# GpSimd's lead in table supertiles grows step by step, in both edge layers

## The chip, the cores and the metric

One core of one Trainium2 chip runs the whole program. The metric is device time in microseconds (us), the median over runs of the same kernel.

## The reference, cut to what matters

A graph with 6,250 nodes and 206,250 edges, sorted by destination, goes through four message-passing layers, each behind a layer norm and a ReLU. The first and third are graph convolutions. The change touches the second (eight edge types) and the fourth (ninety relations):

```python
# second layer ("typed")
A = edge_emb[edge_type].reshape(-1, MSG_DIM, HID_DIM)
h_src = features[edge_src]
msg = jnp.einsum('emh,eh->em', A, h_src)
m = jax.ops.segment_sum(msg, edge_dst, num_segments=n_nodes)   # then a GRU step on m
# fourth layer ("relation")
h_src = h[src]
e = jnp.concatenate([h_src @ Ws.T, he @ Ws.T, h[dst] @ Ws.T], axis=1) @ Wa.T
msg = jnp.einsum('ei,eio->eo', h_src, W_rel[rel_type]) * e
h_out = jax.ops.segment_sum(msg, dst, num_segments=n_nodes)
```

Both gather a row per edge, turn it by a matrix chosen by the edge's type, and sum by destination.

## The kernel before

The edges are cut into 202 supertiles of 1,024 edges (eight tiles of 128, `SUP = 8`). In both edge layers a supertile is done in one of two ways.

- **By matmul.** VectorE compares the keys of the edges with the row numbers (`make_hot`), TensorE multiplies that one-hot matrix with the node table held in SBUF (`gather`), ScalarE takes the result out of PSUM (`sel`), TensorE folds it (`fold_rows`), ScalarE keeps the rows (`keep_rows`, tile `G`), and VectorE and TensorE make the messages and sum them.
- **By table.** A table of every node under every type lies in HBM. GpSimd fetches one row per edge from it by eight indirect DMAs of 128 rows (`fetch_rows` in the typed layer, `fetch_table_rows` in the relation layer). TensorE only has to sum them (`row_sums`, `add_up`).

In the typed layer (`typed_layer`) 122 supertiles go by matmul and 80 by table, two table supertiles to three iterations. In the relation layer (`relation_layer`) the first 11 are "plain" ones, whose 16-number rows GpSimd fetches while the table of 90 relations is still being made; 95 go by matmul and 96 by table, nearly always one table supertile per iteration. (The program's list of iterations there has 106 entries: the 11 plain ones, then 95 by matmul.)

The loop over iterations is written by hand and unrolled; each engine takes its instructions in program order and waits on semaphores. `after[i]` lists the table supertiles `g` whose fetch stands in iteration `i`. The sums of a typed supertile `g` are made three iterations after its place in that list, those of a relation supertile two iterations after. GpSimd's queue holds nothing else here but these fetches, so it can run ahead of the other engines as far as its waits allow. Those waits are only for free row buffers: `rows` has `RG = 8` of them in the typed layer, and `table_rows` has `RT = 12` in the relation layer, of which the last six are the buffers of the plain rows and have to be free of those (`slot_free`). `a_tok` is the semaphore value that says that the sums of a supertile are made and its buffer is free; `gat[i, h]` says that half `h` of the gather of iteration `i` is done.

Lines of the kernel that the rows below name: L1814 and L2205 issue the indirect DMAs (typed, relation), L1833 and L1837 are the typed gather (`ps_g`; L1833 has four matmuls per iteration), L2239 the relation gather (28 matmuls per iteration), L1844 and L2245 are `sel`, L1862 and L2262 `keep_rows`, L1888 the typed sums by type, L1909 the message matmul that frees a typed buffer, L2326 `add_up`.

Of the kernel before, what the change touches and what calls it, by code (L numbers as in the profile page):

```python
# [55 lines left out]
HALVES = 2  # L56
# [9 lines left out]
XC = R90 * RC  # L66
LEAD1, DIRECT1, ROWS_AHEAD = 3, 80, 12
PLAIN, LEAD, DIRECT = 11, 2, 96
SPLIT_FROM = 4
FIRST_TILES = 12  # L70
BEYOND = 1 << 20
# [50 lines left out]
def program(nc, t, wcols, out):  # L122
# [1157 lines left out]
    def layers_fast(h_tok):  # L1280
# [418 lines left out]
        def typed_layer(x_spread, HT):  # L1699
# [7 lines left out]
            RG = 8  # L1707
# [95 lines left out]
                rows8 = last_dram[2 * PK[i]:2 * PK[i] + 2].rearrange("h r e -> (h r) e").rearrange("r (q e) -> r q e", q=1)  # L1803
                keys_tok[i] = k_in[b].by(sp.dma_start(klast[b][:, :], rows8.to_broadcast([8, LASTK, HE])), 16)

            def fetch_rows(g):
                b, k = g % RG, GK[g]
                if g == 0:
                    pool.wait_ge(*index_ready)
                    pool.wait_ge(s_tab.sem, s_tab.n)  # L1810
                if g >= RG:
                    pool.wait_ge(*a_tok[g - RG])
                for j in range(SUP):
                    r_tok_[g] = r_in[b].by(pool.indirect_dma_start(  # L1814
                        rows[b][:, j, :], None, t1_dram, bass.IndirectOffsetOnAxis(ap=idxA[:, k * SUP + j:k * SUP + j + 1], axis=0)), 16)
# [160 lines left out]
            for i in range(n + 3):  # L1976
                if i + 2 < n:
                    load_keys(i + 2)
                if i == n:
                    sp.wait_ge(*hot_tok[n - 1])  # L1980
                    sp.wait_ge(*gat[n - 1, HALVES - 1])
                    load_place(RING, passes.order[::-1][RING])
                if i < n:
                    for g in after[i]:
                        fetch_rows(g)
                if 1 <= i <= n:
                    fold_rows(i - 1)
                if i >= 2 and i - 2 < n:
                    for g in after[i - 2]:
                        make_dst(g)  # L1990
                if i + 1 < n:
                    make_hot(i + 1)
                if i < n:
                    gather(i)
                if i == n:
                    keep_rows(n - 1)
                if 1 <= i <= n:
                    make_typed(i - 1)
                if i >= 2:
                    sum_types(i - 2)  # L2000
                if 2 <= i <= n + 1:
                    keep_types(i - 2)
                if i >= 3:
                    keep_sums(PK[i - 3], m_tok[i - 3], i - 3)
                    store_sums(PK[i - 3], i - 3)
                    for g in after[i - 3][-1:]:
                        keep_sums(GK[g], a_tok[g])
                        store_sums(GK[g])
# [48 lines left out]
        def relation_layer(x_spread, terms, wx, w_ready):  # L2057
# [133 lines left out]
                    r_tok_[r] = r_in[RT - RG + b].by(pool.indirect_dma_start(  # L2191
                        rows[b][:, j, 0:F], None, h_dram, bass.IndirectOffsetOnAxis(ap=srcA[:, r * SUP + j:r * SUP + j + 1], axis=0)), 16)

            def fetch_table_rows(g):
                b, k = g % RT, GK[g]
                if g == 0:
                    pool.wait_ge(*index_ready)
                    for m in range(NT - ST, NT):
                        pool.wait_ge(*stored_tok[m])
                if g >= RT:  # L2200
                    pool.wait_ge(*a_tok[GK[g - RT]])
                elif g >= RT - RG:
                    pool.wait_ge(*slot_free[max(r for r in range(PLAIN) if r % RG == g - (RT - RG))])
                for j in range(SUP):
                    rt_tok[g] = r_in[b].by(pool.indirect_dma_start(  # L2205
                        table_rows[b][:, j, 0:RC], None, t3_dram, bass.IndirectOffsetOnAxis(ap=idxA[:, k * SUP + j:k * SUP + j + 1], axis=0)), 16)
# [146 lines left out]
            for i in range(n + 2):  # L2353
# [2 lines left out]
                    load_edges(i + 1)  # L2356
                if i < n:
                    for g in after[i]:
                        fetch_table_rows(g)
                ahead = 1 if 1 <= i < PLAIN else len(tiles)  # L2360
                for m in tiles[:ahead]:
                    table_tile(m)
# [174 lines left out]
```

## Time and profile before

| | us |
|---|---|
| median of 3 runs | 4372.08 |
| lowest and highest | 4343.05, 4379.72 |
| the profiled execution, its own time | 4370.99 |
| span in the profile, first to last instruction | 4367.2 |
| around the span (4370.99 - 4367.2) | 3.8 |
| typed loop, first to last gather | 1455.3 to 2641.2 |
| relation loop, first table fetch to last gather | 2944.9 to 4334.8 |

Engines are called PE (TensorE matmul), PEld (its weight loads), DVE (VectorE), ACT (ScalarE), POOL (GpSimd) and SP (SyncE). The profile gives each engine's busy time and the time in which it sat idle before an instruction, with what ended that idle time. "issue" means that nothing the profile shows was waited for, "remote" that the releaser was not identified. The clock granted to TensorE is given as a share of full speed: 1.00 is 2.4 GHz and 0.50 is 1.2 GHz; a stretch between has some of each.

### The profile page before, as it was taken

What the parts mean: (1) busy time and instruction counts of PE and PEld (TensorE: products, weight loads), DVE (VectorE), ACT (ScalarE), POOL (GpSimd) and SP (SyncE); (2) the same over time, 40 slices, a digit from 0 to 9 for tenths busy, and PEclk for the clock granted to TensorE, in tenths of its full rate; (3) what the DMA queues carried; (4) which work ended last, traced back from release to release, by engine and by line L of the source; (5) the groups of instructions that cost most, each with busy time, mean ns of one, the idle gap of its engine ahead of it and who ended that gap; (6) DMA issues with size and microseconds to landing.
All of it is one profiled execution on the core that took longest, in us unless ns stands there. A gap on an engine that the chain in (4) does not pass through costs nothing. (4 is left out here: it accounts for less than half of the span.)

```text
span 4367.2 us, 77744 instructions
## 1 busy us (share of the span) xinstructions
PE 3648.1 (84%) x28548; PEld 2129.1 (49%) x28548; DVE 2700.5 (62%) x6415; ACT 1311.5 (30%) x2874; POOL 1902.9 (44%) x1856
## 2 busy tenths in 40 slices
PE   6787879999998378888888886672699989998998
PEld 4565645544554134444444443341455555555555
DVE  8999952332212265666666675442677777777777
ACT  7899920011000022333233231240122222221222
POOL 1000007820000536766667650267366666666650
PEclk8999989998998688988899897765788888888888
DMA  5444468653356312222222225871122212222221
GB/s 148 83 82 82 76 272 294 232 209 132 152 232 258 89 39 45 51 50 49 46 51 51 49 52 165 303 257 21 34 46 44 44 39 44 46 45 41 44 43 40
DMA packets 471195, 445.62 MB, mean 102 GB/s; under 512 B 357553, under 2 KB 406609, under 8 KB 459675
## 3 DMA queue, kind: packets, MB, share of 16 engines
q1 hardware_dynamic: 389178, 391.82, 29.1%
q0 software_dynamic: 55216, 38.70, 6.0%
q10 hardware_dynamic: 26417, 10.05, 0.9%
q8 instruction: 232, 3.80, 0.4%
q14 instruction: 152, 1.25, 0.1%
HBM read 346.18 MB, written 95.85 MB: 101 GB/s over the span
## 5 line engine op out<-in xcount | busy, mean ns | idle before, releaser
L1814 POOL DMA_INDIRECT rows<-typed_table,ring x640 | 758.9, 1186 | 393.3 <-PE ps_x L1909 195.4
L2239 PE MATMUL l_ps_g<-ring,h_part 128*128 128x512 f16 x2660 | 651.7, 406 | 85.9 <-issue 76.5
L1408 PE MATMUL L_ps<-ring,L_T 128*128 128x448 fp8e4 (+1 forms) x4606 | 668.2, 383 | 43.0 <-DMA ring<-adj 38.9
L1875 DVE TENSOR_TENSOR dinvB<-G,tyh 128x1024 f16<-128x1024 f16 x244 | 288.3, 1223 | 404.1 <-ACT G L1862 323.9
L2205 POOL DMA_INDIRECT ring<-typed_table,l_idxA x384 | 397.3, 1035 | 283.6 <-PE l_ps_x L2326 174.8
L1408 PEld LDWEIGHTS L_ps<-ring,L_T 128*128 128x128 f16 (+1 forms) x4606 | 326.5, 104 | 370.1 <-issue 57.9
L2205 POOL DMA_INDIRECT l_rows<-typed_table,l_idxA x384 | 392.8, 1023 | 228.1 <-PE l_ps_x L2326 123.6
L2245 ACT ACTIVATE l_sel<-l_ps_g 128x512 f16<-128x512 f32 x380 | 226.5, 597 | 866.5 <-PE l_ps_g L2239 424.3
L2239 PEld LDWEIGHTS l_ps_g<-ring,h_part 128*128 128x128 f16 x2660 | 276.5, 104 | 430.9 <-issue 165.1
L620 PE MATMUL cells<-keys,lows 128*128 128x147 f16 (+5 forms) x2744 | 373.2, 283 | 118.1 <-DVE keys L581 104.1
L2220 DVE TENSOR_SCALAR ring<-l_krow,W 128x1024 f16<-128x1024 f16 x570 | 234.9, 481 | 328.8 <-remote 215.0
L2274 PE MATMUL l_ps_w<-rel,l_tyh 90*128 90x256 bf16 x2544 | 394.6, 326 | 16.2 <-issue 7.8
L620 PEld LDWEIGHTS cells<-keys,lows 128*128 128x128 f16 x2744 | 286.6, 141 | 202.0 <-DVE keys L581 171.6
L1837 PE MATMUL ps_g<-ring_fifth,h_part 128*128 128x512 f16 x1464 | 363.9, 408 | 15.7 <-issue 15.6
L581 DVE TENSOR_SCALAR keys<-build_or_wx,offset 128x441 f16<-128x441 f16 (+3 forms) x1438 | 366.3, 329 | 0.0
L1420 DVE SCALAR_TENSOR_TENSOR L_Y<-L_ps,L_scale,dinvB 128x448 f32<-128x448 f32 x84 | 57.4, 684 | 493.1 <-PE L_ps L1408 492.7
L1837 PE MATMUL ps_g<-dinvB,h_part 128*128 128x512 f16 x1464 | 357.7, 405 | 0.7 <-issue 0.5
L698 ACT ACTIVATE ring<-cells 128x784 fp8e4<-128x784 f32 x392 | 324.5, 829 | 25.0 <-PE cells L620 24.8
L2274 PEld LDWEIGHTS l_ps_w<-rel,l_tyh 90*128 90x128 bf16 x2544 | 285.9, 115 | 94.3 <-issue 21.4
L1844 ACT ACTIVATE sel<-ps_g 128x512 f16<-128x512 f32 x488 | 262.9, 598 | 160.2 <-PE ps_g L1837 121.4
L2302 DVE TENSOR_TENSOR ring<-l_ps_w,l_G 128x512 f32<-128x512 f32 x380 | 258.2, 682 | 33.4 <-remote 29.5
L2294 DVE TENSOR_REDUCE l_msg<-ring 128x32 f32<-128x512 f32 x424 | 277.5, 675 | 0.0
(369 smaller groups left out, 4430.8 us busy)
## 6 DMA issues: line engine op xcount, KB each, us to landing
ring<-adj SPq DMA_DIRECT2D x67, 2744.0 KB, 10.9
adj<-ring SPq DMA_DIRECT2D x14, 2744.0 KB, 9.1
typed_table<-ring SPq DMA_DIRECT2D x49, 765.0 KB
ring_fifth<-src_div_mod_rows SPq DMA_DIRECT2D x122, 256.0 KB
l_krow<-src_div_mod_rows SPq DMA_DIRECT2D x95, 256.0 KB
l_trow<-type_row SPq DMA_DIRECT2D x106, 180.0 KB
attr<-in_he POOLq DMA_DIRECT2D x25, 512.0 KB, 6.6
klast<-last_keys SPq DMA_DIRECT2D x81, 128.0 KB
```

The lines of the kernel that those rows point to most:

```text
L581: ins = dve.tensor_scalar(keys[g % OB][:, j, 0:C], iotaC[:, 0:C], offset[g // BG % 2][:, g % BG, j:j + 1], HIT, ALU.is_equal, ALU.mult)
L620: ins = pe.matmul(to, lows[g // QG % 3][:, :, g % QG * KT + j], made[:, (a1 - a) * NT:(b1 - a) * NT], start=j == FIRST[h], stop=j == LAST[ ...
L698: act.activation(ring[c % RING][:, :, gl * GD:(gl + 1) * GD].rearrange("p k (h d) -> p k h d", h=2), cells[g % CB][:, :, 0:HD * NT].rearra ...
L1408: ins = pe.matmul(bank[at:at + rows, 0:CH], d["T"][q][:, k, 0:rows], ring[r][:, k, :], start=n < side, stop=n >= NT - side, tile_position= ...
L1814: r_tok_[g] = r_in[b].by(pool.indirect_dma_start(rows[b][:, j, :], None, t1_dram, bass.IndirectOffsetOnAxis(ap=idxA[:, k * SUP + j:k * SUP ...
L1837: ins = pe.matmul(ps_g[2 * h + p][:, 0:HE], parts[p][:, j, :], hot[b][:, j, h * HE:(h + 1) * HE], start=False, stop=j == GJ - 2)
L1844: selt[i, h] = c_sel.by(act.activation(sel[b][2 * h + p][:, :], ps_g[2 * h + p][:, 0:HE], ACT.Relu))
L1875: typed_tok[i] = c_typed.by(dve.tensor_tensor(typed[b][:, p, :, :, :], gp, ty, ALU.mult))
L2205: rt_tok[g] = r_in[b].by(pool.indirect_dma_start(table_rows[b][:, j, 0:RC], None, t3_dram, bass.IndirectOffsetOnAxis(ap=idxA[:, k * SUP + ...
L2239: ins = pe.matmul(ps_g[p][:, 0:HE], parts[p][:, j, :], hot[b][:, j, h * HE:(h + 1) * HE], start=j == 0, stop=j == GJ - 1)
L2274: ins = pe.matmul(ps_w[q][:, (j % 2) * 256:(j % 2 + 1) * 256], tyh[i % 3][:, j * P:(j + 1) * P], rel[:, p, :], start=p == 0, stop=p == 2)
L2294: return c_msg.by(dve.tensor_reduce(m[:, 2 * q:2 * q + 2, 0:F], prod[q], AX.X, ALU.add))
```

## The change

Before, the first 8 (typed) and 12 (relation) table supertiles have no wait for the sums, so GpSimd fetches them one after another. Now a number `lead` says how many supertiles GpSimd may be ahead of the sums: 3 for `g` up to 3, 4 for 4 to 7, and one more every four, until it reaches 8 at `g = 20` in the typed layer and 12 at `g = 36` in the relation layer. From there on the waits are as before. The first three supertiles, which have no sums to wait for, wait for the gather two iterations before theirs. Nothing is computed differently, and no instruction is added but waits.

```diff
+FIRST_LEAD = 4
@@ typed_layer
-            def fetch_rows(g):
+            def fetch_rows(g, i):
...
-                if g >= RG:
-                    pool.wait_ge(*a_tok[g - RG])
+                lead = min(RG, FIRST_LEAD + g // 4 - 1)
+                if g >= lead:
+                    pool.wait_ge(*a_tok[g - lead])
+                elif i >= 2:
+                    pool.wait_ge(*gat[i - 2, HALVES - 1])
@@ relation_layer
-            def fetch_table_rows(g):
+            def fetch_table_rows(g, i):
...
-                if g >= RT:
-                    pool.wait_ge(*a_tok[GK[g - RT]])
-                elif g >= RT - RG:
+                lead = min(RT, FIRST_LEAD + g // 4 - 1)
+                if g >= lead:
+                    pool.wait_ge(*a_tok[GK[g - lead]])
+                elif by_matmul[i - 2]:
+                    pool.wait_ge(*gat[i - 2, HALVES - 1])
+                if RT - RG <= g < RT:
                     pool.wait_ge(*slot_free[max(r for r in range(PLAIN) if r % RG == g - (RT - RG))])
```

GpSimd's queue at the start of the typed loop, before the change; each buffer `rows0` to `rows7` takes eight DMAs, and a wait stands in brackets:

```order
L1814 DMA rows0<-typed_table_8,ring0 128x16 [waits table_out,index_in]
L1814 DMA rows0<-typed_table_8,ring0 128x16 x7
L1814 DMA rows1<-typed_table_8,ring0 128x16 x8
L1814 DMA rows2<-typed_table_8,ring0 128x16 x8
L1814 DMA rows3<-typed_table_8,ring0 128x16 x8
L1814 DMA rows4<-typed_table_8,ring0 128x16 x8
L1814 DMA rows5<-typed_table_8,ring0 128x16 x8
L1814 DMA rows6<-typed_table_8,ring0 128x16 x8
L1814 DMA rows7<-typed_table_8,ring0 128x16 x8
L1814 DMA rows0<-typed_table_8,ring0 128x16 [waits pe_types_and_messages]
```

The same place after the change (the lines of the file have moved down by four there):

```order
L1818 DMA rows0<-typed_table_8,ring0 128x16 [waits pe_gathered,table_out,index_in]
L1818 DMA rows0<-typed_table_8,ring0 128x16 x7
L1818 DMA rows1<-typed_table_8,ring0 128x16 [waits pe_gathered]
L1818 DMA rows1<-typed_table_8,ring0 128x16 x7
L1818 DMA rows2<-typed_table_8,ring0 128x16 [waits pe_gathered]
L1818 DMA rows2<-typed_table_8,ring0 128x16 x7
L1818 DMA rows3<-typed_table_8,ring0 128x16 [waits pe_types_and_messages]
L1818 DMA rows3<-typed_table_8,ring0 128x16 x7
L1818 DMA rows4<-typed_table_8,ring0 128x16 [waits pe_types_and_messages]
L1818 DMA rows4<-typed_table_8,ring0 128x16 x7
```

64 DMAs with one wait ahead of them have become eight groups of eight with a wait ahead of each. The DMAs and their order are the same.

GpSimd's queue at the start of the relation loop's table fetches, before the change (`ring3` holds the first six of the twelve buffers, `l3_rows0` to `l3_rows5` are the other six):

```order
L2205 DMA ring3<-typed_table_90,l3_idxA 128x17 [waits l3_table_out3,l3_table_out4,l3_table_out2,l3_table_out5,l3_table_out1,l3_table_out6,l3_table_out0,l3_index_in]
L2205 DMA ring3<-typed_table_90,l3_idxA 128x17 x47
L2205 DMA l3_rows0<-typed_table_90,l3_idxA 128x17 [waits dve_products]
L2205 DMA l3_rows0<-typed_table_90,l3_idxA 128x17 x7
```

And after it, the second group of eight, the fourth, and the first into `l3_rows0`:

```order
L2212 DMA ring3<-typed_table_90,l3_idxA 128x17 [waits pe_gathered]
L2212 DMA ring3<-typed_table_90,l3_idxA 128x17 x7
L2212 DMA ring3<-typed_table_90,l3_idxA 128x17 [waits pe_summed]
L2212 DMA ring3<-typed_table_90,l3_idxA 128x17 x7
L2212 DMA l3_rows0<-typed_table_90,l3_idxA 128x17 [waits dve_products,pe_summed]
L2212 DMA l3_rows0<-typed_table_90,l3_idxA 128x17 x7
```

Here 96 DMAs whose only waits were for the table and for plain rows long used have become twelve groups of eight, each behind a gather or behind sums of TensorE.

## Rows read from the trace of the kernel before

**Rows 1.** The page: busy time by engine, and the span in 40 slices
```profile
PE 3648.1 (84%) x28548; PEld 2129.1 (49%) x28548; DVE 2700.5 (62%) x6415; ACT 1311.5 (30%) x2874; POOL 1902.9 (44%) x1856
...
PE   6787879999998378888888886672699989998998
```

**Rows 2.** Busy time of each engine (and instructions) in stretches of the typed loop
```profile
core 0: us, PE busy (x) PEld busy (x) DVE busy (x) ACT busy (x) POOL busy (x), PEclk, DMA share, GB/s
1488.00:1546.00 58.00, 8.03 (x25) 2.53 (x25) 0.00 (x0) 0.00 (x0) 37.74 (x40) 0.54 0.07 6
1588.00:2598.00 1010.00, 871.36 (x7812) 454.60 (x7812) 665.98 (x1255) 303.76 (x825) 695.46 (x575) 0.89 0.23 49
```

**Rows 3.** L1833 alone (PE, PEld), four matmuls to an iteration, in stretches
```profile
1455.00:1546.00 91.00, 1.62 (x12) 0.35 (x12) 0.61 0.12 23
1546.00:1588.00 42.00, 2.19 (x20) 0.51 (x20) 0.90 0.12 39
1588.00:2598.00 1010.00, 53.56 (x432) 12.44 (x432) 0.89 0.23 49
2598.00:2645.00 47.00, 2.37 (x24) 0.60 (x24) 0.99 0.18 46
```

**Rows 4.** Timeline of the typed loop's start: GpSimd, then ScalarE (start, duration)
```profile
1536.89 0.94 POOL L1814 DMA_INDIRECT rows<-typed_table,ring  x1 [0.30 <-issue]
1588.30 0.97 POOL L1814 DMA_INDIRECT rows<-typed_table,ring  x1 [50.47 <-PE ps_x L1909]
...
1546.77 0.38 ACT L1862 ACTIVATE G<-ps_x 128x256 f16<-128x256 f32 x1 [66.13 <-remote]
```

**Rows 5.** Busy time of each engine in stretches of the relation loop
```profile
2976.00:3077.00 101.00, 7.72 (x31) 2.86 (x30) 5.32 (x10) 1.79 (x3) 69.75 (x74) 0.54 0.09 7
3200.00:3500.00 300.00, 285.08 (x2277) 177.57 (x2276) 235.04 (x542) 68.30 (x158) 185.25 (x178) 0.89 0.24 45
```

**Rows 6.** L2239 alone (PE, PEld), 28 matmuls to an iteration, in stretches
```profile
2955.00:3086.00 131.00, 18.75 (x56) 6.48 (x57) 0.58 0.13 18
3086.00:3116.00 30.00, 20.62 (x84) 8.65 (x84) 0.93 0.14 35
3200.00:3500.00 300.00, 150.23 (x621) 64.51 (x620) 0.89 0.24 45
4255.00:4320.00 65.00, 36.56 (x167) 16.12 (x165) 1.00 0.14 33
```

**Rows 7.** Timeline of the relation burst: ScalarE, then GpSimd
```profile
3022.18 0.60 ACT L2245 ACTIVATE l_sel<-l_ps_g 128x512 f16<-128x512 f32 x1 [48.82 <-remote]
...
3067.06 0.94 POOL L2205 DMA_INDIRECT l_rows<-typed_table,l_idxA  x1 [0.30 <-issue]
3116.76 1.11 POOL L2205 DMA_INDIRECT ring<-typed_table,l_idxA  x1 [48.76 <-PE l_ps_x L2326]
```

**Rows 8.** Timeline around a run of 24 DMAs: GpSimd, then TensorE
```profile
1619.63 1.30 POOL L1814 DMA_INDIRECT rows<-typed_table,ring  x1 [7.89 <-PE ps_x L1909]
...
1654.63 0.94 POOL L1814 DMA_INDIRECT rows<-typed_table,ring  x1 [0.30 <-issue]
1659.59 2.00 POOL L1814 DMA_INDIRECT rows<-typed_table,ring  x1 [4.01 <-PE ps_x L1909]
...
1648.67 0.19 PE L1888 MATMUL ps_x<-dsth,dinvB 128*128 128x64 f16 x1 [0.43 <-issue]
```

**Rows 9.** Waits in 1588 to 2600: in total, times, longest
```profile
POOL rows L1814 <- PE ps_x L1909: 195.4, 34, 50.5
ACT G L1862 <- remote: 147.5, 15, 13.6
```

**Rows 10.** Timeline where GpSimd has short breaks: GpSimd, then ScalarE
```profile
1934.35 0.97 POOL L1814 DMA_INDIRECT rows<-typed_table,ring  x1 [6.07 <-PE ps_x L1909]
...
1985.34 1.34 POOL L1814 DMA_INDIRECT rows<-typed_table,ring  x1 [0.87 <-remote]
...
1990.87 0.38 ACT L1862 ACTIVATE G<-ps_x 128x256 f16<-128x256 f32 x1 [5.41 <-issue]
```

More of the change, by code:

```diff
@@ L1984, in typed_layer @@
                     for g in after[i]:
-                        fetch_rows(g)
+                        fetch_rows(g, i)
                 if 1 <= i <= n:
@@ L2358, in relation_layer @@
                     for g in after[i]:
-                        fetch_table_rows(g)
+                        fetch_table_rows(g, i)
                 ahead = 1 if 1 <= i < PLAIN else len(tiles)
```

## The prediction

> **What bounds the kernel now.** I read the page first. TensorE is busy 84% of the span, more than any other engine, but its row of 40 slices has two holes, a 3 in slice 14 and a 2 in slice 28 [rows 1]. These are the starts of the two edge loops. So I asked for busy time by stretch there, then for the timeline.
>
> In the typed loop, between 1488 and 1546, TensorE did 25 matmuls in 58 us, VectorE and ScalarE nothing, and GpSimd issued 40 indirect DMAs without a break [rows 2]. ScalarE waited 66.13 us for rows that TensorE had to fold, and went on at 1546.77, nine us after GpSimd's last DMA of the burst at 1536.89 [rows 4]. In the relation loop TensorE did 31 matmuls in the 101 us from 2976 to 3077, while GpSimd issued 74 DMAs [rows 5]; one wait of ScalarE for TensorE's gather took 48.82 us, and GpSimd's last DMA of the burst began at 3067.06 [rows 7]. The DMA engines were busy 7 and 9% in these stretches [rows 2, 5], so the transfers are not what is full. What the rows show is that TensorE and the signals it gives nearly stop while GpSimd issues on and on, and that they come back when it stops. I call this the stall. The cause inside the chip is not to be seen in them.
>
> It isn't only at the start. When GpSimd issues three supertiles without a break (24 DMAs, from 1619.63), TensorE falls into the same slow step at 1648.67, 29 us in, and GpSimd's own wait for TensorE ends it: it idles 4.01 us and issues again at 1659.59 [rows 8]. ScalarE's waits of this sort come to 147.5 us in 15 times between 1588 and 2600 [rows 9]. Against that stands a place, from 1934.35 to 2010, where GpSimd issued 48 DMAs with three breaks of under 0.9 us, one of which is shown, and ScalarE's longest wait for `G` was 5.41 us [rows 10]. A short break can be enough.
>
> **The pace without and with GpSimd.** Counting L1833 (four to an iteration), the first three iterations took 91 us; the next five, with GpSimd idle, 42 us or 8.4 each; then 108 took 1010 us, 9.35 each; the last six, again without GpSimd, 7.8 each [rows 3]. Counting L2239 (28 to an iteration), the relation loop's first two took 131 us, the next three 10.0 each, the steady part 300 x 28 / 621 = 13.5 each, and the tail 65 x 28 / 167 = 10.9 each [rows 6].
>
> **The change, part by part.**
>
> *The burst goes.* The first three typed iterations should take 3 x 8.4 = 25 us in place of 91: -66. The first two table iterations of the relation loop should take 2 x 13.5 = 27 in place of 131: -104. Together -170.
>
> *The free stretch behind it goes too.* After its burst GpSimd now waits 50.47 us for the first freed buffer in the typed loop [rows 4] and 48.76 us in the relation loop [rows 7], and the others run at the free pace. With DMAs spread there, five typed iterations at 9.35 in place of 8.4 cost +5, and three relation iterations at 13.5 in place of 10.0 cost +10. Sum so far: -155.
>
> *The waits themselves.* A wait on sums long made costs nothing that a row shows: GpSimd's step from DMA to DMA is 0.94 + 0.30 in the burst with or without one. Are rows late with a lead of three? No. A typed supertile with lead 3 may be fetched about four and a half iterations, or 36 us, ahead of its sums, and a fetch takes 8 x (695.46 / 575 + 0.30) = 12.1 us [rows 2]. In the relation loop a supertile may be fetched about three iterations ahead, 40 us, for 8 x (185.25 / 178 + 0.30) = 10.7 us [rows 5]. The first three, behind the gather two iterations earlier, have as much. I cost this part at 0; its cover is 20 us or more in either loop.
>
> *The ramp.* This is where time can be lost. Every fourth supertile gets its lead raised, so its wait is satisfied by the same sums as the one before: four supertiles are let go by three sums. In the typed loop three sums take 4.5 iterations, 38 us at 8.4; four fetches take 48.4 us. In the relation loop three sums take 40.5 us at 13.5, or 33 at the tail's pace, and four fetches 42.8. GpSimd is late against its permits in the whole ramp (`g` 3 to 19, and 3 to 35), its waits are satisfied when it comes to them, and it issues without a break. By rows 8 a stall then begins 29 us into such a run. If it holds TensorE until GpSimd has used up its permits, a typed cycle of four costs 48.4 - 29 = 19 us of stall and some 2.5 after it, and takes 4.5 x 7.9 (the pace between 8.4 and 7.8 with no stall in it) + 22 = 57.5 us, where 4.5 x 9.35 = 42 are spent now: +15.5, for 17 / 4 = 4.25 cycles +66. A relation cycle has 42.8 - 29 + 2.5 = 16.5 us of stall and takes 3 x 11.5 (my choice between 10.9 and 13.5, nearer to the pace without a stall) + 16.5 = 51, in place of 40.5: +10.5, for 33 / 4 = 8.25 cycles +87. The upper price of the ramp is +153, the whole of the gain. The lower is 0: no stall comes that does not come now.
>
> I take about half, +75. A stall also holds back the signals that GpSimd waits for, since they come from TensorE as well: in each run of 24 it stopped GpSimd at the very next supertile [rows 8]. So a run should seldom use all the permits I counted, and rows 10 show that breaks under 1 us can keep the stall away. Against zero speaks that unbroken runs are what the ramp makes.
>
> Spreading the DMAs makes each of them longer. An indirect DMA took 37.74 / 40 = 0.94 us of GpSimd while VectorE stood still, and 695.46 / 575 = 1.21 us while it worked [rows 2]. The Trainium skill, page "SBUF — State Buffer", section "SBUF: two separate sides", says that GpSimd is locked out and can't write DMA descriptors while VectorE runs in a mode that takes the port pair they share. The trace agrees in direction. By that rule the supertiles moved out of the burst cost 8 x 0.27 = 2.1 us of GpSimd more each; by 0.94 us the typed cycle's stall would be 4 x 8 x (0.94 + 0.30) - 29 = 11 us and not 19. The sum here goes by the measured 1.21, so it stands without the rule.
>
> Sum against the profiled execution: 4370.99 - 155 + 75 = 4291. The median of the three runs, 4372.08, stands 1 us above it, so I predict **4292 us**, -1.8%. About 1% (44 us) is what a measurement of this kernel can tell from no change.
>
> **The rivals.**
>
> *The ramp gives all back.* GpSimd has to be 8 and 12 supertiles ahead in the end, and if every us beyond an unbroken 29 us stops TensorE, it makes no difference when that is paid. For it: the burst and the runs of 24 look alike, and the cycle above shows no slack for GpSimd. Against: rows 10. Price +153: 4370. To this side also belongs that the change doesn't do what it says, if the stall comes from something else at the start of the loops; 4372. Against that: it ends each time GpSimd stops. Chance of no change 0.33.
>
> *All is kept.* The ramp costs nothing and -155 stays: 4216. For it: the stretch of rows 10, and that the relation loop's steady part has two iterations in 27 us and hardly a stall. Chance of 4250 or less 0.20.
>
> *Slower.* One mechanism: in the relation ramp GpSimd becomes the bound for 33 supertiles, and the stall of each cycle lasts longer than I took it, because TensorE's late signals hold VectorE and ScalarE as well and the pipeline has to fill again at 1.2 GHz (the granted clock was 0.54 in the stall [rows 5]). From 24 us of stall per relation cycle, not 16.5, a cycle costs 34.5 + 24 - 40.5 = 18 more, 8.25 cycles 148, and with the typed 66 the ramp costs 214: 4371 - 155 + 214 = 4430. It decides from 22.5 us of stall per cycle on (17 x 8.25 + 66 - 155 = +48). Against: in the loop now a stall ends within 10 us of its begin. Chance 0.13.
>
> *My forecast,* part of the ramp's price paid: between 4250 and 4328, chance 0.34.
>
> **How the numbers follow.** Faster by over 1% is my forecast and "all is kept": 0.34 + 0.20 = 0.54. Within 1% 0.33, slower by over 1% 0.13. The range reaches from the full gain, 4216, rounded to 4210, to 4395, a little over no change, since a ramp that costs 25 more than all of the gain is still within the first rival; outside it I leave 0.07 below and 0.12 above.
>
> **What would show it.** In the profile after, slices 14 and 28 of TensorE should read 6 or more, and the three first typed iterations should be gone through in about 25 us, the two in the relation loop in about 27: if not, the first term is wrong. In the typed ramp (to the 34th iteration) and the relation ramp (to the 49th) I expect GpSimd busy nearly without a break and long waits of ScalarE for `G` and `sel`, 10 to 20 us each; their sum there is the price of the ramp. If there are none, the time is near 4216; if there is one per three or four supertiles, near 4370. GpSimd's waits of 50 us behind the bursts should be gone. The steady parts should keep 9.35 and 13.5 us per iteration. The prediction is wrong if a stall needs no unbroken run, or if rows come too late for the sums with a lead of three, which would show as waits of TensorE for the DMA.

## The result, and the profile after

The changed kernel took 4386.6 us (median of 42 runs, 4352.9 to 4417.9) and the kernel before, on the same chip, 4364.3 (42 runs): a ratio of 1.0078, 95% interval [1.0059, 1.0097]. It is 0.8% slower where I had forecast 1.8% faster. The profiled execution's span is 4377.8 us against 4367.2; the 10.6 us between the two traces are what they can explain, a part of the median's difference.

From the page of the kernel after, as [rows 1]: the span, the busy time of the engines, and TensorE's and GpSimd's 40 slices.

```profile
span 4377.8 us, 77750 instructions
...
PE 3672.9 (84%) x28548; PEld 2142.5 (49%) x28548; DVE 2709.6 (62%) x6415; ACT 1310.8 (30%) x2874; POOL 1905.8 (44%) x1856
...
PE   6787879999998677788898886678777789998998
...
POOL 1000007820000276677677640345566656666650
```

The two holes are gone: slices 14 and 28, a 3 and a 2 before, read 6 and 8. But in slices 30 to 32 TensorE stands at 7 where 9 stood [rows 1]. Here is what answers to [rows 2] and [rows 3], after: the old burst's stretch by engine, then L1837 alone (the old L1833, four matmuls to an iteration).

```profile
core 0: us, PE busy (x) PEld busy (x) DVE busy (x) ACT busy (x) POOL busy (x), PEclk, DMA share, GB/s
1488.00:1546.00 58.00, 48.13 (x415) 24.17 (x413) 37.43 (x70) 17.92 (x47) 35.55 (x30) 0.91 0.19 43
```

```profile
1461.00:1485.00 24.00, 1.41 (x12) 0.34 (x12) 0.91 0.23 65
1485.00:1533.00 48.00, 2.19 (x20) 0.51 (x20) 0.89 0.18 38
1533.00:1722.00 189.00, 9.80 (x64) 2.14 (x64) 0.83 0.19 41
1722.00:1905.00 183.00, 8.79 (x72) 1.96 (x72) 0.85 0.21 46
1905.00:2629.00 724.00, 38.90 (x316) 9.27 (x316) 0.91 0.24 50
```

The first three iterations took 24 us, the next five 9.6 each, then 16 at 11.8, 18 at 10.2, and the last 79 at 9.16, which is the pace of before. The same for the relation loop, against [rows 6]: L2246 alone (the old L2239, 28 to an iteration).

```profile
2949.00:2975.00 26.00, 14.63 (x56) 5.82 (x56) 0.91 0.20 43
2975.00:3014.00 39.00, 20.19 (x84) 8.58 (x84) 0.96 0.19 44
3014.00:3071.00 57.00, 25.23 (x84) 9.57 (x84) 0.73 0.19 33
3071.00:3499.00 428.00, 169.46 (x672) 69.08 (x672) 0.83 0.20 35
3499.00:3624.00 125.00, 55.79 (x224) 23.31 (x224) 0.83 0.22 41
3624.00:4274.00 650.00, 325.71 (x1344) 138.69 (x1344) 0.88 0.24 44
```

The first two took 26 us and the next three 13 each. Then the 24 iterations of the fourth row took 428 us, 17.8 each. In the kernel before the same 24 iterations are this stretch, 13.4 each, at a granted clock of 0.88 and not 0.83:

```profile
3166.00:3488.00 322.00, 163.65 (x673) 70.14 (x673) 0.88 0.24 45
```

Put together from the times at which an iteration's first gather starts, each loop's own first gather as zero (us):

| | before | after | after - before |
|---|---|---|---|
| typed, 3 iterations in | 94.4 | 24.0 | -70.4 |
| 8 | 133.3 | 72.3 | -61.0 |
| 24 | 293.6 | 260.6 | -33.0 |
| 42 | 462.0 | 444.3 | -17.7 |
| 121, the last | 1185.9 | 1168.2 | -17.7 |
| relation, 2 table iterations in | 131.0 | 25.8 | -105.2 |
| 5 | 164.4 | 64.8 | -99.6 |
| 8 | 210.9 | 122.5 | -88.4 |
| 32 | 532.9 | 550.0 | +17.1 |
| 40 | 651.5 | 674.8 | +23.3 |
| 88 | 1308.1 | 1325.2 | +17.1 |

So the start gained 61.0 + 99.6 = 160.6 us, and the ramp took 61.0 - 17.7 = 43 and 99.6 + 23.3 = 123 back: 166 in all. Behind the ramp the relation loop won 6.2 again (from +23.3 to +17.1), so the two loops together end within 1 us of where they ended before. What is left of the 10.6 us is the typed loop's first gather, 6.1 us later, and the stretch between the loops, 5.8 longer; nothing that the change touches stands there, and I leave it as scatter.

What a ramp cycle looks like, in the typed loop: the timeline after of GpSimd and then of ScalarE. From 1533.51 on GpSimd issued 32 DMAs without a break.

```profile
1533.51 0.97 POOL L1818 DMA_INDIRECT rows<-typed_table,ring  x1 [1.45 <-PE ps_x L1913]
1534.79 1.79 POOL L1818 DMA_INDIRECT rows<-typed_table,ring  x1 [0.31 <-issue]
...
1577.52 0.94 POOL L1818 DMA_INDIRECT rows<-typed_table,ring  x1 [0.30 <-issue]
1582.91 1.17 POOL L1818 DMA_INDIRECT rows<-typed_table,ring  x1 [4.45 <-PE ps_x L1913]
...
1578.22 0.38 ACT L1866 ACTIVATE G<-ps_x 128x256 f16<-128x256 f32 x1 [19.43 <-remote]
```

ScalarE's wait for `G` was 19.43 us; TensorE was in its slow step from 1562.7, 29 us into the run, to 1581.7. There were three such runs of 32 in the typed ramp, with 19.0, 20.4 and 17.7 us of slow steps, and three shorter stalls of 9 to 11 us (the kernel before has four of 6 to 10 us in that part of the loop).

In the relation ramp a run of two supertiles was enough. GpSimd, then TensorE, then busy times by stretch:

```profile
3069.23 1.43 POOL L2212 DMA_INDIRECT l_rows<-typed_table,l_idxA  x1 [5.00 <-PE l_ps_x L2333]
...
3089.55 0.94 POOL L2212 DMA_INDIRECT l_rows<-typed_table,l_idxA  x1 [0.30 <-issue]
3092.61 0.94 POOL L2212 DMA_INDIRECT l_rows<-typed_table,l_idxA  x1 [2.11 <-remote]
...
3083.03 0.17 PE L2261 MATMUL l_ps_x<-fold,l_sel 128*128 128x16 f16 x1 [0.52 <-issue]
3083.75 0.24 PE L2261 MATMUL l_ps_x<-fold,l_sel 128*128 128x16 f16 x3 [0.55 <-issue]
3085.16 0.26 PE L2261 MATMUL l_ps_x<-fold,l_sel 128*128 128x16 f16 x4 [1.16 <-issue]
```

```profile
3069.00:3081.00 12.00, 11.18 (x102) 7.24 (x101) 10.26 (x24) 2.86 (x6) 9.33 (x9) 1.00 0.29 51
3081.00:3092.00 11.00, 3.71 (x24) 1.43 (x24) 2.44 (x6) 0.19 (x1) 7.37 (x8) 0.60 0.34 52
```

In the first half of the run TensorE did 102 matmuls, in the second 24, with the clock at 0.60. Between 3069 and 3500 GpSimd issued such a run of 16 or 24 eight times, once per raised lead, and TensorE thinned out in the second half of every one. From iteration 8 to 32 the kernel before has no run like that: behind every eight DMAs GpSimd waits 2.0 to 4.1 us for sums.

A run of 16 is not enough everywhere, though. In the typed loop of the kernel before there are fifteen of them behind the burst (a gap of over 0.6 us ends a run), and in thirteen TensorE was idle for less than 4 us of some 24. One of those:

```profile
1678.00:1703.00 25.00, 23.49 (x219) 12.22 (x219) 18.39 (x36) 8.60 (x23) 20.28 (x16) 0.93 0.27 55
```

### The profile page after: what moved, and what is told of

Same layout as the page of the kernel before. It is cut to its first block and busy times, and to the rows that moved or that the text cites. A ratio compares the mean times of both kernels' runs of the same rounds, so it can differ in the third digit from the quotient of the medians.

```text
span 4377.8 us, 77750 instructions
## 1 busy us (share of the span) xinstructions
PE 3672.9 (84%) x28548; PEld 2142.5 (49%) x28548; DVE 2709.6 (62%) x6415; ACT 1310.8 (30%) x2874; POOL 1905.8 (44%) x1856
## 5 line engine op out<-in xcount | busy, mean ns | idle before, releaser
L2246 PE MATMUL l_ps_g<-ring,h_part 128*128 128x512 f16 x2660 | 654.5, 405 | 67.6 <-issue 39.5
L2246 PEld LDWEIGHTS l_ps_g<-ring,h_part 128*128 128x128 f16 x2660 | 274.3, 104 | 417.4 <-issue 148.5
L2281 PE MATMUL l_ps_w<-rel,l_tyh 90*128 90x256 bf16 x2544 | 405.5, 330 | 21.9 <-DVE ring L2309 12.7
L1841 PE MATMUL ps_g<-ring_fifth,h_part 128*128 128x512 f16 x1464 | 354.7, 401 | 4.7 <-issue 4.5
```

The source lines that it names most:

```text
L1841: ins = pe.matmul(ps_g[2 * h + p][:, 0:HE], parts[p][:, j, :], hot[b][:, j, h * HE:(h + 1) * HE], start=False, stop=j == GJ - 2)
L2246: ins = pe.matmul(ps_g[p][:, 0:HE], parts[p][:, j, :], hot[b][:, j, h * HE:(h + 1) * HE], start=j == 0, stop=j == GJ - 1)
L2281: ins = pe.matmul(ps_w[q][:, (j % 2) * 256:(j % 2 + 1) * 256], tyh[i % 3][:, j * P:(j + 1) * P], rel[:, p, :], start=p == 0, stop=p == 2)
```

## The experiments

Each kernel ran beside the kernel before, on three chips whose times for the kernel before were 4445.2 (e1 to e4), 4364.1 (e5 to e8) and 4461.7 us (e9 to e12), so the ratios are what is compared, and times in us only within a chip or against a chip of the same pace (the traces above are of one at 4364). One trace can differ from the next by some tens of us in a stretch with stalls: e8 and e11 below have the same code up to the 24th typed iteration, and took 134.8 and 166.5 us from the 8th to it, on chips 2% apart; e5 and e6 have the same code up to the twelfth table supertile of the relation loop, and took 116.8 and 86.1 us for six iterations there, on one chip. A stretch read from one trace alone is weaker evidence than the ratios. Two questions stand behind them. Is it the growth of the lead that gives the gain back, or the small lead itself (e1 to e4)? And does the stall come from unbroken runs of DMAs, so that a short break prevents it, or from the amount that GpSimd fetches beyond what is used, whatever its breaks (e5 to e12)? Diffs are against the kernel before unless they say otherwise.

**e1: the held lead without its growth.** Of the change, only the lead's line differs, in both loops:

```diff
-                lead = min(RG, FIRST_LEAD + g // 4 - 1)
+                lead = 3 if g < 4 else 4
```

> Lead 3 for the first four table supertiles and 4 from there to the end, in both loops; it never grows. Theory A (the ramp pays back the burst: the loss is the growth of the lead itself, which lets GpSimd issue without a break and stalls TensorE): the head starts stay (-61 us by iteration 6 of the typed loop, -100 us by iteration 16 of the relation loop, as in the traces of before and after) and nothing is paid back, the steady pace stays at 9.35 and 13.5 us an iteration; ratio to before about 0.963 (-160 us of 4364), and no wait of ScalarE for rows over 15 us after the loops' first ones. Theory B (the small lead is the harm: row buffers are needed against late rows): slower than before, 1.005 to 1.03, with waits of TensorE for the fetched rows.

Measured: 0.9847 [0.9766, 0.9928]. The growth is what costs. At table iteration 8 of the relation loop it stood at 126.9 us, like the change, and 24 iterations later at 470.6, against 550.0 for the change and 532.9 before. It missed the 0.963 because not all of the start's gain was kept: against e3 and e4, which leave one loop as it was and ran on the same chip, it was 82 us ahead at relation iteration 8, 60 at iteration 88 and 44 at the last, 94, and at the typed loop's end 39.

The last 16 us of that are the price of a small lead. With a lead of 12 GpSimd issues its last fetch 86 us before the last gather begins (kernel before), and the last six relation iterations go at the pace without DMAs: 65.7 us, the same in the kernel before, the changed one and e3. With a lead of four the fetches last until the end, and the six took 81.7 us (84.2 in e9 and 79.2 in e12; 81.4 in e7, with a lead of six).

**e2: the lead grows three times as slowly.** Against the change:

```diff
-                lead = min(RG, FIRST_LEAD + g // 4 - 1)
+                lead = min(RG, FIRST_LEAD + g // 12 - (g < 4))
```

> As the change, but the lead grows by one every twelve supertiles, not every four. Theory A: twelve supertiles need 145 us of GpSimd in the typed loop and 128 us in the relation loop, and eleven sums take 16.5 iterations x 9.35 = 154 us and 11 x 13.5 = 148 us, so GpSimd keeps its breaks and the ramp costs little; ratio 0.965 to 0.980. Theory B: between the change and the lead of four, ratio 1.005 to 1.02. Theory C (only the first eight or twelve supertiles matter and what was lost later has another cause, such as the position of the new waits): same as the change, 1.005 to 1.01.

Measured: 1.0033 [0.9986, 1.0079]. A miss: I had 0.965 to 0.980 by theory A, and B and C, with 1.005 as their lower end, are no better borne out. Spread over three times the supertiles, the raises cost nearly the same. That fits a price per raise, and not a price that slack can absorb, as I had thought. The relation loop's trace shows it: a run of 16 or 24 starts at 3197.7, 3361.1, 3527.2, 3694.7, 3859.5, 4025.9 and 4188.0, one per raise and some 165 us apart. From iteration 8 to 88 the loop took 1230.2 us, against 1131.4 in e3, which leaves it as it was: 14 us for each of the seven raises. One of them, its first half and its second:

```profile
3361.00:3372.00 11.00, 10.87 (x61) 6.28 (x62) 9.98 (x24) 1.93 (x6) 8.44 (x9) 0.69 0.27 54
3372.00:3383.00 11.00, 4.49 (x45) 2.98 (x43) 3.89 (x9) 1.19 (x2) 8.32 (x8) 0.81 0.21 39
```

**e3 and e4: one loop each.** e3 has the change in `fetch_rows` alone, e4 in `fetch_table_rows` alone.

```diff
             def fetch_rows(g, i):
...
+                lead = min(RG, FIRST_LEAD + g // 4 - 1)
```

> The change in the typed loop alone. The trace of after has the typed loop 18 us ahead at its end, so ratio 0.996 (0.992 to 1.000) by theory A, with 61 us gained by iteration 6 and 44 of them paid back by iteration 50.

```diff
             def fetch_table_rows(g, i):
...
+                lead = min(RT, FIRST_LEAD + g // 4 - 1)
```

> The change in the relation loop alone. The trace of after has the relation loop 100 us ahead at iteration 16 and 23 us behind from iteration 50 on, so ratio 1.005 (1.002 to 1.009) by theory A.

Measured: 1.0016 [0.9972, 1.0061] and 1.0039 [0.9992, 1.0086], for 0.996 and 1.005 expected. Neither loop alone is told from no change. In their traces, of the same chip, the changed typed loop was 5 us longer than the unchanged one (1208.3 against 1203.2), and the changed relation loop 34 us longer at iteration 88 (1374.8 against 1340.4). Each ramp eats about the gain of its own loop, the relation loop's more than that (in the traces of before and after the typed loop kept 18 us of its gain, here none).

**e5: the full lead, with a break after each supertile at the start.** No lead is held; GpSimd only waits until the previous supertile's own eight DMAs have landed.

```diff
             def fetch_rows(g):
...
+                if 0 < g < RG:
+                    pool.wait_ge(*r_tok_[g - 1])
@@
             def fetch_table_rows(g):
...
+                if 0 < g < RT:
+                    pool.wait_ge(*rt_tok[g - 1])
```

> The kernel before, and in its first 8 (typed) and 12 (relation) table supertiles GpSimd waits until the eight DMAs of the supertile ahead have landed, a break of some 2 us after each. Theory D (the stall needs GpSimd to issue two or more supertiles without a break; in the steady part of the relation loop breaks of 2 us are there after each supertile and no stall): the burst no longer stops TensorE, the first three typed iterations take under 45 us in place of 91 and the first two relation iterations under 60 in place of 131, ratio about 0.970. Theory E (what counts is how many DMAs GpSimd issues per time, short breaks or not): the burst stops TensorE as before and lasts 7 x 2 and 11 x 2 us longer, ratio 1.005 to 1.010.

Measured: 0.9911 [0.9888, 0.9935], between the two expectations. The first iterations came out as theory D had them (24.6 us for three typed ones, 29.8 for two in the relation loop). In the typed loop there was no stall while the rule held, though GpSimd ran as far ahead as before: eight iterations took 61.6 us, against 133.3 before and 72.3 after the change. When it ended, at `g` = 8, GpSimd was behind its permits and issued 64 DMAs unbroken. Its timeline at the start of that run, then busy times by stretch:

```profile
1547.59 0.94 POOL L1816 DMA_INDIRECT rows<-typed_table,ring  x1 [2.82 <-DMA rows<-typed_table,ring]
1548.83 1.26 POOL L1816 DMA_INDIRECT rows<-typed_table,ring  x1 [0.30 <-issue]
```

```profile
1488.00:1546.00 58.00, 54.00 (x517) 28.99 (x515) 46.17 (x87) 20.80 (x56) 42.03 (x31) 1.00 0.26 58
...
1545.00:1585.00 40.00, 37.58 (x366) 20.14 (x364) 29.90 (x58) 12.89 (x35) 30.24 (x24) 1.00 0.30 62
1585.00:1643.00 58.00, 7.14 (x52) 5.12 (x51) 6.04 (x11) 2.80 (x8) 39.18 (x41) 0.53 0.09 9
```

TensorE did 517 matmuls in the stretch where it did 25 before [rows 2], and then 52 in a stretch of the same length 40 us later. The stall was moved, not removed, which a theory that looks only at the amount fetched cannot tell from one that looks at unbroken runs; the next run can.

In the relation loop the breaks did not hold the stall off to the end of the rule. It began at 3007, in the seventh supertile, while GpSimd still broke off for 1.6 to 1.8 us after each eight DMAs (the rule ended with the run of 32 DMAs that began at 3060.2). Busy times of that stretch, and of the stretch at the same place in e6, the next run, where the relation loop's code up to there is the same and the stall did not come:

```profile
3007.00:3060.00 53.00, 28.12 (x120) 11.26 (x120) 17.65 (x39) 3.92 (x9) 34.95 (x37) 0.61 0.13 16
...
2935.00:2988.00 53.00, 47.60 (x383) 28.93 (x381) 41.95 (x95) 11.72 (x26) 36.41 (x35) 0.90 0.25 43
```

So a break makes the stall rarer and doesn't rule it out.

**e6: the break before every supertile, in the whole of both loops.** As e5, with `if g:` in both places.

```diff
+                if g:
+                    pool.wait_ge(*r_tok_[g - 1])
...
+                if g:
+                    pool.wait_ge(*rt_tok[g - 1])
```

> As e5, but GpSimd waits so before every supertile of both loops. Theory D: the typed loop's later stalls (147 us of ScalarE's waits) go too, but GpSimd needs 14 us for a supertile and so 28 for two, as much as three iterations take now; ratio 0.96 to 0.97. Theory E: 1.01 to 1.03, since GpSimd loses 160 to 190 us.

Measured: 0.9734 [0.9678, 0.9791], just short of theory D's 0.96 to 0.97 and far from E's. The breaks are of this size:

```profile
1478.59 1.39 POOL L1816 DMA_INDIRECT rows<-typed_table,ring  x1 [0.30 <-issue]
1481.61 1.17 POOL L1816 DMA_INDIRECT rows<-typed_table,ring  x1 [1.63 <-DMA rows<-typed_table,ring]
...
1492.29 1.28 POOL L1816 DMA_INDIRECT rows<-typed_table,ring  x1 [0.30 <-issue]
1496.58 0.94 POOL L1816 DMA_INDIRECT rows<-typed_table,ring  x1 [3.01 <-DMA rows<-typed_table,ring]
```

The typed loop, first gather to last, fell from 1185.9 to 1068.8 us. It gained more than the burst: the runs of 24 of [rows 8] are gone too. In the relation loop 94.5 us were won by table iteration 8, but only 31.3 were left at iteration 88: the stretch from 8 to 32 took 374.8 us against 322.0, with no run of over eight DMAs in it. So breaks do not make building a lead of twelve free there. (The stretch between the loops was 24 us longer than before in this trace; why is not shown.)

**e7: the kernel before with a lead of six,** a burst of 48 DMAs in either loop.

```diff
-                if g >= RG:
-                    pool.wait_ge(*a_tok[g - RG])
+                if g >= 6:
+                    pool.wait_ge(*a_tok[g - 6])
@@
-                if g >= RT:
-                    pool.wait_ge(*a_tok[GK[g - RT]])
-                elif g >= RT - RG:
+                if g >= 6:
+                    pool.wait_ge(*a_tok[GK[g - 6]])
+                if RT - RG <= g < RT:
```

> The kernel before with six row buffers used of the 8 and 12 from the start to the end: the burst is 48 DMAs in both loops, and nothing grows. If the stall lasts as long as the burst, the relation loop's start is 6 x 10 = 60 us shorter and the typed loop's 2 x 10 = 20, and neither is paid back: ratio 0.982. If a small lead does harm in the steady part, as the lead of four might (its relation loop kept 60 of 85 us), the ratio is 0.99 or above.

Measured: 0.9904 [0.9865, 0.9942]. The relation loop was 64 us ahead at iteration 8 for six supertiles fewer in the burst, 10.7 each, a little over the 8 x 1.24 = 9.9 that eight DMAs take in the burst. The burst's price is about the time it lasts. A third of those 64 was lost by iteration 88 (42 left) and another 16 us in the last six iterations, as in e1. That is the second of the two expectations, 0.99 or above because a smaller lead costs something later.

**e8: the change, with breaks in the ramp only** (`g` under 20 and under 36).

Against the change:

```diff
+                if 0 < g < 20:
+                    pool.wait_ge(*r_tok_[g - 1])
...
+                if 0 < g < 36:
+                    pool.wait_ge(*rt_tok[g - 1])
```

> The changed kernel, and in the ramps (the first 20 and 36 supertiles) GpSimd waits until the DMAs of the supertile ahead have landed. Theory D: the stalls of the relation ramp, one per two supertiles issued back to back, are gone, and the 122 us that the ramp paid back are kept: ratio to before 0.965 to 0.975. Theory E: the ramp costs as much as in the change, ratio 1.005 to 1.015.

Measured: 0.9954 [0.9913, 0.9996], outside both expectations. The typed ramp had no long stall (24 iterations took 200.9 us, against 260.6 after the change). When the rule ended, GpSimd issued 64 DMAs unbroken from 1745.6 on. Busy times from 30 us into that run:

```profile
1776.00:1830.00 54.00, 4.50 (x20) 2.38 (x20) 0.65 (x1) 1.14 (x3) 38.79 (x41) 0.50 0.08 6
```

20 matmuls in 54 us, 290 us into the loop, with the lead at its full size: this is the start's stall at another place. It needs neither the start of a loop nor a growing lead.

In the relation loop the breaks brought back little of the ramp's price. Here are the 21 iterations from the 8th to the 29th, all of them inside the rule: L2250 in e8, then L2246 after the change, then L2239 before.

```profile
3065.30:3413.00 347.70, 156.74 (x589) 63.66 (x589) 0.82 0.22 37
...
3071.90:3444.60 372.70, 145.43 (x589) 59.92 (x590) 0.83 0.20 35
...
3166.00:3447.00 281.00, 144.62 (x588) 61.60 (x587) 0.88 0.23 44
```

Of 92 us that the ramp cost there, 25 came back with the unbroken runs gone. The other 67 were lost with a break of 1.6 us or more before every eight DMAs.

**e9 and e12: breaks, and a small lead.** e9 is e6 with e1's lead in the relation loop; e12 has e1's lead in both.

In the relation loop of both:

```diff
+                if g:
+                    pool.wait_ge(*rt_tok[g - 1])
...
+                lead = 3 if g < 4 else 4
```

> Typed loop: the kernel before with a wait for the landing of the supertile ahead before each one (as in e6). Relation loop: the same wait, and the lead held at 3 and then 4, as in e1. If stall and lead are two separate costs, the typed loop takes 1069 us from first to last gather as in e6 (1186 before), and the relation loop keeps the some 90 us that e6 and e1 both had at iteration 19 and then lost or partly lost: ratio to before 0.955 to 0.960. If the relation loop's steady part needs its twelve buffers once GpSimd has breaks, it loses them again: 0.973 as e6.

> Lead of three and then four in both loops, and the wait for landing before every supertile; against e9 only the typed loop differs. If the typed loop needs no more than four ahead: as e9, 0.955 to 0.960. If it does, the typed loop takes 20 us or more longer than in e9.

Measured: 0.9615 [0.9556, 0.9675] and 0.9659 [0.9588, 0.9730], the two best, and not to be told apart. The typed loop took 1100.8 us with eight buffers' lead and 1102.8 with four. The relation loop reached iteration 88 at 1260.6 and 1260.9 us. With the lead held at four the ramp's price is gone there: from iteration 8 to 32 they took 335.2 and 328.8 us, where e11 below, on the same chip with breaks and a growing lead, took 400.9. The prices of a small lead that e1 showed at the loop's end are there too (84.2 and 79.2 us for the last six iterations, 65.7 in e11).

**e10: a break before every second supertile,** so that runs of 16 are allowed.

```diff
+                if g and g % 2 == 0:
+                    pool.wait_ge(*r_tok_[g - 1])
...
+                if g and g % 2 == 0:
+                    pool.wait_ge(*rt_tok[g - 1])
```

> As e6, but the wait for landing stands only before every second supertile, so that runs of 16 DMAs (20 to 24 us) without a break are allowed. Theory D with a length of over 16 DMAs: the typed loop as fast as in e6 or some us faster (GpSimd loses half as much), relation loop alike; ratio 0.970 to 0.975. Theory D with a length of under 16 (in the relation ramp of the change every run of 16 had a stall): stalls of 8 to 12 us come back wherever GpSimd is behind, ratio 0.985 to 1.0.

Measured: 1.0293 [1.0245, 1.0341], slower than the kernel before; outside both expectations. At the relation loop's start a break after every 16 DMAs, of 1.6 to 2.7 us, did not end the stall: five iterations took 155.3 us, where e11 on the same chip took 76.0. (In the typed loop it helped: 75.2 us for eight iterations.) Behind the start GpSimd fell into pairs in most of the loop, where before it had issued one supertile at a time: 16 DMAs with a gap of 1.16 us in the middle, then a wait of 10 us. One of them, and the busy times of the steady part:

```profile
3189.39 2.25 POOL L2209 DMA_INDIRECT l_rows<-typed_table,l_idxA  x1 [10.05 <-PE l_ps_x L2330]
...
3202.44 0.94 POOL L2209 DMA_INDIRECT l_rows<-typed_table,l_idxA  x1 [1.16 <-remote]
...
3211.24 0.94 POOL L2209 DMA_INDIRECT l_rows<-typed_table,l_idxA  x1 [0.30 <-issue]
3223.42 2.25 POOL L2209 DMA_INDIRECT l_rows<-typed_table,l_idxA  x1 [11.23 <-PE l_ps_x L2330]
```

```profile
3700.00:4150.00 450.00, 361.00 (x2690) 213.56 (x2691) 284.05 (x645) 81.00 (x189) 236.65 (x221) 0.84 0.21 36
```

The same stretch of e9, on the same chip:

```profile
3700.00:4150.00 450.00, 403.92 (x3145) 247.41 (x3142) 331.01 (x758) 95.58 (x222) 270.25 (x261) 0.88 0.24 42
```

2690 matmuls against 3145: two supertiles back to back, all the time, cost 14% of the relation loop's pace. The gap of 1.16 us in the middle was no cure there.

**e11: the change, with a break before every supertile.**

```diff
+                if g:
+                    pool.wait_ge(*r_tok_[g - 1])
...
+                lead = min(RG, FIRST_LEAD + g // 4 - 1)
```

> The changed kernel with the wait for landing before every supertile. The ramp then has no unbroken runs and none follow it (in e8 the stall came when the rule ended: 64 DMAs without a break from 1746 and 32 from 3423). Theory D: as e6, ratio 0.970 to 0.976, so the held lead adds nothing to the breaks. If the held lead is worth something by itself, under 0.970.

Measured: 0.9759 [0.9721, 0.9796], as e6 within their intervals. With the breaks there, the held and growing lead adds nothing: the whole profit is the breaks'. In the relation loop the growing lead still costs: 400.9 us from iteration 8 to 32, 72 more than in e12, though no run is longer than eight DMAs. From the 8th to the 29th, L2250 in e11 and then in e12, as the three rows at e8:

```profile
2988.20:3336.00 347.80, 153.46 (x589) 62.98 (x589) 0.83 0.22 38
...
2998.70:3288.50 289.80, 142.71 (x588) 60.51 (x588) 0.88 0.23 43
```

The 347.8 us are what e8 took for them, in another run on another chip. One thing differs in GpSimd's timeline: with the growing lead it hardly waits for sums, and the break before a supertile is mostly 1.6 to 1.8 us (the middle one of the 38 from `g` = 4 on is 1.72); in e12 these breaks are 3.1 us on average. Whether it is that which slows TensorE no run separates.

## Why the prediction was wrong

The sign was wrong: what came true is the first rival, "the ramp gives all back". The measured 4386.6 us lie within the stated range, but only on the far side of no change.

**The burst goes: right.** I had -66 and -104 for the first iterations, and +5 and +10 for the free stretch behind them, -61 and -94. The traces show -61.0 and -99.6, as -70.4 + 9.4 and -105.2 + 5.6; in the typed loop two errors of 4 us cancel, which is luck.

**The waits themselves: right.** In the trace after, no wait of TensorE in either loop ends with a DMA, so no rows were late with a lead of three or four. In e9, which holds it at four in the relation loop throughout, none does either.

**The steady parts: right.** 9.16 us per typed iteration (9.35 forecast), and 13.5 per relation iteration in the last 48 (13.5).

**The typed ramp's mechanism: right, its number near.** I had a stall from 29 us into an unbroken run of four supertiles, 19 us long, and 2.5 us behind it. The first run shows 29.2 and then 19.0, of which 3 us are behind the last DMA. But there were three full ones, not 4.25, and the price was 43 us where the upper price was 66. The run itself was 45 us long, not 48.4. With 0.94 us for every DMA the run would have been 40 us and the stall 11, so the mixed length that I used was the better one: single DMAs of the run took up to 1.79 us until 1557.5, and 0.94 or 0.95 behind that; VectorE did nothing from 1562 to the run's end. The Trainium skill, page "SBUF — State Buffer", section "SBUF: two separate sides", says that GpSimd can't write DMA descriptors while VectorE works in a mode that takes their shared ports. The trace agrees in direction.

**The step that failed is "I take about half, +75".** The ramp took 166, more than my upper price of 153. The reason I gave, that a stall's late signals stop GpSimd early and that short breaks keep the stall away, did not hold where it mattered. GpSimd did stop early, after two supertiles and not four, and the ramp cost as much all the same; and in e5, e8 and e11 the relation loop stalled or slowed down with breaks of 1.6 us or more before every eight DMAs. In the relation ramp the price was 105.5 us for the eight cycles between iterations 8 and 32, 13.2 each, where I had 10.5 as the most. The size was near, for another reason than mine: I had a stall 29 us into a run of 43 us. The run was 21 us long, only two supertiles, since GpSimd was not late against its permits for four of them; and the stall began 11 to 15 us into it. I had taken the 29 us from one run in the typed loop [rows 8] and used it for a loop that I had not looked at outside the burst: the trace of before has two runs of 16 there, at 3524.1 and 3951.3, and TensorE was idle for 8 and 7 us of their 20. Each raise of the lead makes one such run, and there are eight or nine. A price of 13 to 15 us for each raise (13.2 here, 14 in e2, and 120 us for eight in e4) would have led to that rival and its 4370, against the 4381.6 of the profiled execution. But the run's own stall is not the whole of that price: with the runs broken up, 67 of 92 us were still lost (e8, and e11 with the same time).

One sum of the rival "Slower" is off: 17 x 8.25 + 66 - 155 is +51, and with the 16.5 us that 22.5 us of stall give it is +47, where +48 stands. It changes nothing.

The deeper error is what I took the burst's cost to be. In the typed loop it is not the size of the lead but how long GpSimd issues without a break; the change shortened the first and left the second free. e5, e6 and e8 separate the two there: the full lead with breaks has no stall at the start, and the stall comes where the breaks end. In the relation loop both count. Breaks took the burst's stall away (in e6 whole, in e5 up to the seventh supertile), but a lead that grows costs 50 to 70 us with breaks or without (e6, e8, e11), and one that is held at four does not (e9, e12).

**What stays open.** What in the chip joins GpSimd's stream of indirect DMAs to TensorE's slow step: no run here separates DMA descriptors, semaphores and instruction fetch. Why building a lead of twelve costs 53 us in the relation loop with breaks in it (e6), and 72 when it is built in steps (e11). Why the stall came in e5's relation loop and not in e6's, with the same code up to there. Where e1 lost the some 20 us of each loop's gain that went elsewhere than in the last six relation iterations. And not every long run stalls: thirteen of fifteen typed runs of 16 didn't, and after the ramp the changed kernel's typed loop had a run of 40 DMAs (1897.7 to 1958.3) with TensorE only thinned out at its end.

## What to carry to other kernels

When an engine stalls others by issuing without a break, limit first how long it may issue at a stretch, and only then how far ahead it may be: a wait for its own previous group to land was worth 2.7% here, and with a lead of four in the relation loop 3.8%. If a small lead is kept, keep it small: growing it gave the gain back. It has a price of its own at the loop's end, where a large one leaves the last iterations free of fetches (16 us here). A limit that is relaxed in steps hands out permits in pairs, so ask of each step what the engine does with two permits at once. And a threshold read from one loop's run holds for that loop; price the other from both sides by its own rows, or take the worse.

## What the hardware showed that I had not expected

- TensorE's step in a stall is even: small matmuls or groups of them start 0.72 and 1.41 us apart (3083.03, 3083.75, 3085.16), with the granted clock at 0.50 to 0.60. With the DMA engines at 7 to 9% busy in the long stalls of the typed loop and the burst, it isn't transfers that fill the time.
- A break of 1.6 to 2.9 us every eight DMAs was enough to keep TensorE at 517 matmuls where it had done 25 (e5, typed loop); in the relation loop of the same run breaks of 1.6 to 1.8 us were not, and 120 matmuls were done in 53 us.
- The same DMAs, in the same number, cost 14% more time per relation iteration by coming in pairs (784 against 689 us from iteration 40 to 88, e10 against e12 on one chip; the lead differs too, twelve against four).
